# Gathering rows of x for 36 of 391 chain steps during stage one of a graph network kernel

### Which function is being tuned?

```python
h = relu(layernorm(x))                                  # L0 input, 3125 x 256
hp = relu(h @ W_pool.T + b_pool)
m = hp[src] * edge_weight                               # 50000 x 256
neigh = segment_max(m, dst)                             # 0 where a node has no edge
x = x + h @ W_self.T + b_self + neigh @ W_neigh.T + b_neigh
h = relu(layernorm(x))                                  # input of the second layer
x = x + L1_gnn(h, src, dst, edge_type, ...)             # attention per edge type, sums per node
```

### Which lines change?

Every tenth group of 4 steps from group 12 on, 9 groups or 36 steps in all, is no longer gathered from hp. The Pool gathers the same edges' rows of x (an input) while stage one runs; it loads the list of sources itself for that. VectorE makes their mean and variance, for 7 groups inside stage one's loop and for 2 at the first chain steps. The 7 groups are put aside in DRAM (`xg_d`) and read back one at a time by the sync engine. Beside the chain ScalarE makes the layer norm and relu of these rows, TensorE turns them and multiplies by W_pool, adds the bias, and ScalarE's relu writes the finished rows where the chain takes them. The self products now have one PSUM buffer instead of two, and the rings of one-hot tiles have 7 places instead of 9. In the chain `e_at` puts the steps of group n at 40n plus a fixed number; for n = 0 the first number counts.

```diff
+    XQ0, XQS, NX = 12, 10, 9
+    XQ = [XQ0 + XQS * n for n in range(NX)]
+    GQ = [q for q in range(NGJ) if q not in XQ]
+    assert XQ[-1] < NGJ - 1 and GJ * D == 1024
...
+    xg_d = nc.dram_tensor("xg_d", [(NX - 2) * P, GJ * D], fp32, kind="Internal").ap()
...
+        xr = [sbt(f"xr{r}", [P, GJ * D], fp32, chains) for r in range(2)]
+        est = sbt("est", [P, NX * GJ * 6], fp32, chains)
+        emv = sbt("emv", [P, NX * GJ * 2], fp32, chains)
+        ers = sbt("ers", [P, NX * GJ], fp32, chains)
+        enb = sbt("enb", [P, NX * GJ], fp32, chains)
+        est3 = est[:, :].rearrange("p (t c) -> p t c", c=6)
+        emv3 = emv[:, :].rearrange("p (t c) -> p t c", c=2)
+
+        def edge_stats(eng, n, rows, done):
+            for k in range(GJ):
+                ins = eng.bn_stats(est3[:, n * GJ + k, :], rows[:, k * D:(k + 1) * D])
+            ins.then_inc(done, 1)
+
+        def edge_means(eng, n, done):
+            for k in range(GJ):
+                ins = eng.bn_aggr(emv3[:, n * GJ + k, :], est3[:, n * GJ + k, :])
+            ins.then_inc(done, 1)
+
+        RINGE = 3
+        rows_in_of = [nc.alloc_semaphore(f"edge_rows_in{r}") for r in range(RINGE)]
+
+        def edge_order(n):
+            return (n - 2) % NX
+
+        def edge_rows_in(n):
+            o = edge_order(n)
+            return rows_in_of[o % RINGE], 16 * GJ * (o // RINGE + 1) + (16 * 3 if o % RINGE == 0 else 0)
...
+                def store_edges(n):
+                    eng.wait_ge(*edge_rows_in(n + 2))
+                    eng.dma_start(xg_d[n * P:(n + 1) * P, :], xs[n][:, :]).then_inc(xs_out, 16)
+
+                store_edges(0)
                 for i in range(NG):
+                    if i + 1 < NX - 2:
+                        store_edges(i + 1)
...
+                most = (P - 1) * CH
+                rows_of = A["src"][0:most].rearrange("(p e) -> p e", e=CH)
+                eng.wait_ge(src_set, 1)
+                eng.dma_start(chain_src[0:WIN, :], rows_of[0:WIN, :]).then_inc(rows_in_of[0], 16)
+                eng.dma_start(chain_src[WIN:P - 1, :], rows_of[WIN:P - 1, :]).then_inc(rows_in_of[0], 16)
+                eng.dma_start(chain_src[P - 1:P, 0:CL], A["src"][most:E].rearrange("(p e) -> p e", p=1)).then_inc(rows_in_of[0], 16)
...
+                def edge_rows(n, to):
+                    if edge_order(n) >= RINGE:
+                        eng.wait_ge(*edge_rows_in((n - RINGE) % NX))
+                    sem = edge_rows_in(n)[0]
+                    for k in range(GJ):
+                        j = XQ[n] * GJ + k
+                        eng.indirect_dma_start(to[:, k * D:(k + 1) * D], None, A["x"],
+                                               bass.IndirectOffsetOnAxis(ap=chain_src[:, j:j + 1], axis=0)).then_inc(sem, 16)
+
+                eng.wait_ge(rows_in_of[0], 16 * 3)
+                for n in range(2, NX):
+                    edge_rows(n, xs[n - 2])
+                for n in range(2):
+                    edge_rows(n, xr[n])
...
+                eng.memset(chain_src[:, :], 0).then_inc(src_set, 1)
                 eng.memset(x[:, (NT - 1) * D:NT * D], 0.0).then_inc(x_pad, 1)
-                eng.memset(chain_src[:, :], 0)
...
+                    if 1 <= i <= NX - 2:
+                        n = i + 1
+                        eng.wait_ge(*edge_rows_in(n))
+                        edge_stats(eng, n, xs[n - 2], est_made)
+                        eng.wait_ge(est_made, 2 * n - 3)
+                        edge_means(eng, n, est_made)
...
-            node_hot = s2("node_hot", [P, BJ * WIN], bf16, 9)
-            win_hot = s2("win_hot", [P, BJ * NT], bf16, 9)
...
+            zrow = first_state[0:1, :]
+            esd = s("esd", [P, NX * GJ], fp32)
+            xT = wraw[:, 2 * D:6 * D]
+            node_hot = s2("node_hot", [P, BJ * WIN], bf16, 7)
+            win_hot = s2("win_hot", [P, BJ * NT], bf16, 7)
...
-            X_ADD = X_MM + 44
-            B0, BS, RINGB = 72, 5, 9
+            X_ADD = X_MM + 22
+            B0, BS, RINGB = 72, 5, 7
+            E_VAR, E_ROOT, E_NB = 2, 6, 9
+            EST_VAR, EST_NB = 5, 6
+
+            def e_at(n, first, later):
+                return first if n == 0 else (XQ[n] - XQ0) * GJ + later
+
+            E_H, E_TURN, E_COPY, E_MM, E_RELU = ([e_at(n, a, b) for n in range(NX)] for a, b in
+                                                 ((12, -6), (14, -4), (22, 14), (24, 16), (34, 34)))
...
             def row_at(j):
-                return gath[j // GJ % RINGG][:, j % GJ * D:(j % GJ + 1) * D]
+                to = xr[XQ.index(j // GJ) % 2] if j // GJ in XQ else gath[slot_of(j // GJ)]
+                return to[:, j % GJ * D:(j % GJ + 1) * D]
...
+                    n = at(q, XQS * GJ // HJ * 2 - 3, XQS * GJ // HJ, NX - 2)
+                    if n is not None:
+                        eng.wait_ge(gw_ready, (XQ[n] + 1) * GJ)
+                        wait(eng, xr_load, 16 * n)
+                        eng.dma_start(xr[n % 2][:, :], xg_d[n * P:(n + 1) * P, :]).then_inc(xr_load, 16)
...
-                for q in range(NGJ):
-                    if q >= RINGG:
-                        eng.wait_ge(gw_ready, (q - RINGG + 1) * GJ)
+                for n, q in enumerate(GQ):
+                    if n >= RINGG:
+                        eng.wait_ge(gw_ready, (GQ[n - RINGG] + 1) * GJ)
                     for j in range(q * GJ, min(CH, (q + 1) * GJ)):
                         eng.indirect_dma_start(row_at(j), None, hp_d[:, :],
-                                               bass.IndirectOffsetOnAxis(ap=chain_src[:, j:j + 1], axis=0)).then_inc(got[q % RINGG], 16)
+                                               bass.IndirectOffsetOnAxis(ap=chain_src[:, j:j + 1], axis=0)).then_inc(got[slot_of(q)], 16)
...
-                    if j % GJ == 0:
-                        eng.wait_ge(got[q % RINGG], (q // RINGG) * (16 * GJ) + 16 * min(GJ, CH - q * GJ))
+                    if j % GJ == 0 and q in XQ:
+                        eng.wait_ge(ehp_ready, XQ.index(q) + 1)
+                    elif j % GJ == 0:
+                        eng.wait_ge(got[slot_of(q)], (GQ.index(q) // RINGG) * (16 * GJ) + 16 * min(GJ, CH - q * GJ))
...
+                    if j in E_H:
+                        n = E_H.index(j)
+                        if n == 0:
+                            eng.wait_ge(est_done, EST_NB)
+                        if n >= 2:
+                            eng.wait_ge(xr_load, 16 * (n - 1))
+                        for k in range(GJ):
+                            t = n * GJ + k
+                            row = xr[n % 2][:, k * D:(k + 1) * D]
+                            ins = eng.activation(row, row, ACT.Relu, scale=ers[:, t:t + 1], bias=enb[:, t:t + 1])
+                        ins.then_inc(eh_ready, 1)
+                    if j in E_COPY:
+                        eng.wait_ge(eT_ps, E_COPY.index(j) + 1)
+                        eng.activation(xT, bank(4, 2), ACT.Copy).then_inc(eT_ready, 1)
+                    if j in E_RELU:
+                        n = E_RELU.index(j)
+                        eng.wait_ge(emm_ready, n + 1)
+                        eng.activation(xr[n % 2][:, :], bank(4, 2), ACT.Relu).then_inc(ehp_ready, 1)
...
+                def turn_edges(n):
+                    if n >= 1:
+                        eng.wait_ge(ehp_ready, n)
+                    eng.wait_ge(eh_ready, n + 1)
+                    for k in range(GJ):
+                        for hf in range(2):
+                            c = k * D + hf * P
+                            ins = eng.transpose(bank(4, 2)[:, c:c + P], xr[n % 2][:, c:c + P], ident[:, :])
+                    ins.then_inc(eT_ps, 1)
+
+                def edge_product(n):
+                    eng.wait_ge(eT_ready, n + 1)
+                    for k in range(GJ):
+                        to = bank(4, 2)[:, k * D:(k + 1) * D]
+                        for hf in range(2):
+                            eng.matmul(to, xT[:, k * D + hf * P:k * D + hf * P + P], wpT[:, hf * D:(hf + 1) * D], start=hf == 0, stop=False)
+                        ins = eng.matmul(to, ones[0:1, :], pool_row, start=False, stop=True)
+                    ins.then_inc(emm_ready, 1)
...
+                    if j < 2:
+                        eng.wait_ge(*edge_rows_in(j))
+                        edge_stats(eng, j, xr[j], est_done)
+                        eng.wait_ge(est_done, 2 * j + 1)
+                        edge_means(eng, j, est_done)
```

More of the change, by code:

```diff
@@ L126, in gnn_two_layers @@
         ones = sbt("ones", [P, P], fp32, chains)
+        wpT = sbt("wpT", [P, 2 * D], fp32, chains)
+        xr = [sbt(f"xr{r}", [P, GJ * D], fp32, chains) for r in range(2)]
[20 more added lines that the diff above has]
+            return rows_in_of[o % RINGE], 16 * GJ * (o // RINGE + 1) + (16 * 3 if o % RINGE == 0 else 0)
         def hT_of(i):
@@ L142, in sem @@
                 return first_sems[-1]
-            wpT = s("wpT", [P, 2 * D], fp32)
+            xs = s2("xs", [P, GJ * D], fp32, NX - 2)
```

(92 more changed lines are left out.)

### What did one profiled run look like?

How to read it: one execution, slowest core, us unless ns; L and a number is a source line. 1 busy time by engine, 2 the same in 40 slices (tenths; PEclk the granted TensorE clock), 3 DMA queues, 4 the chain that set the end, 5 groups by cost and what they waited for, 6 DMA issues and landing times. The chain is left out here.

```text
span 1282.9 us, 18519 instructions
## 1 busy us (share of the span) xinstructions
PE 902.3 (70%) x4921; PEld 707.4 (55%) x4921; DVE 898.2 (70%) x2620; ACT 602.0 (47%) x1486; POOL 831.9 (65%) x868
## 2 busy tenths in 40 slices
PE   7622255452225111079998999999999999999994
PEld 6511133232215110058876777777777777777783
DVE  6477476576566644445767888888888888888868
ACT  6433333333333333313345566566556556655554
POOL 0277777777777777755167777777777777777212
PEclk9865555555555555589999999999999999999998
DMA  6568666866666566634666777777777777777242
GB/s 160 135 196 285 203 220 209 313 225 203 230 209 203 204 212 222 206 113 136 167 196 203 230 231 231 231 231 233 242 231 233 231 231 233 236 233 231 82 112 86
DMA packets 100772, 263.56 MB, mean 205 GB/s; under 512 B 21094, under 2 KB 42117, under 8 KB 94530
## 3 DMA queue, kind: packets, MB, share of 16 engines
q0 software_dynamic: 53856, 164.87, 42.7%
q1 hardware_dynamic: 45026, 95.76, 22.2%
q10 hardware_dynamic: 1792, 1.75, 0.5%
HBM read 192.92 MB, written 68.25 MB: 204 GB/s over the span
## 5 line engine op out<-in xcount | busy, mean ns | idle before, releaser
L675 POOL DMA_INDIRECT gath<-hp_d,chain_src x391 | 371.3, 950 | 169.3 <-issue 166.3
L1362 POOL DMA_INDIRECT gbuf<-pm_d,srcs x350 | 336.2, 961 | 119.1 <-issue 102.9
L901 DVE SCALAR_TENSOR_TENSOR hist<-hist,smask,ps 128x256 f32<-128x256 f32 x390 | 186.8, 479 | 197.4 <-ACT ps L717 186.2
L717 ACT ACTIVATE ps<-gath,chain_w 128x256 f32<-128x256 f32 x391 | 164.2, 463 | 320.5 <-DMA gath<-hp_d,chain_src 302.4
L1589 ACT ACTIVATE ps<-ps 128x512 f32<-128x512 f32 x210 | 122.1, 582 | 192.1 <-PE ps L1497 192.1
L1497 PE MATMUL ps<-gbuf,ident 128*128 128x256 f32 x700 | 210.1, 382 | 0.0
L1495 PE MATMUL ps<-qw,halves 128*128 x1254 | 206.1, 273 | 4.1 <-DVE qw L1695 4.1
L1758 DVE TENSOR_TENSOR acc<-ps,acc 112x272 f32 x418 | 182.1, 436 | 11.8 <-PE ps L1519 10.3
L820 PE MATMUL ps<-win_hot,node_hot 128*112 128x28 bf16 x391 | 44.4, 254 | 194.3 <-DVE win_hot L988 194.3
L1519 PE MATMUL ps<-gbuf,placed 128*112 128x272 f32 x700 | 174.7, 393 | 1.2 <-ACT placed L1608 1.2
L1779 DVE CUSTOM_DVE_ANT_0 gbuf<-ps,w2b 128x256 f32<-128x256 f32 x350 | 133.7, 419 | 49.0 <-ACT ps L1589 49.0
(11 more groups left out here) (285 smaller groups left out, 1318.9 us busy)
## 6 DMA issues: line engine op xcount, KB each, us to landing
hist_d<-hist SPq DMA_DIRECT2D x48, 1024.0 KB, 4.6
gath<-hp_d,chain_src POOLq DMA_INDIRECT x391, 2.8
wn<-node_row_d SPq DMA_DIRECT2D x26, 224.0 KB
key<-node_row_d SPq DMA_DIRECT2D x26, 224.0 KB, 3.4
gbuf<-pm_d,srcs POOLq DMA_INDIRECT x350, 3.8
hb_d<-gbuf SPq DMA_DIRECT2D x7, 448.0 KB, 3.2
qw<-hb_d SPq DMA_DIRECT2D x7, 448.0 KB, 9.2
pm_d<-gbuf SPq DMA_DIRECT2D x3, 1024.0 KB, 4.6
```

Source lines behind the costliest of these rows:

```text
L675: eng.indirect_dma_start(row_at(j), None, hp_d[:, :], bass.IndirectOffsetOnAxis(ap=chain_src[:, j:j + 1], axis=0)).then_inc(got[q % RINGG] ...
L717: eng.activation(weighted_at(j), row_at(j), ACT.Copy, scale=chain_w[:, j:j + 1]).then_inc(gw_ready, 1)
L901: eng.scalar_tensor_tensor(out=state_at(j), in0=state_at(j - 1) if j else first_state[:, :], scalar=smask[:, j:j + 1], in1=weighted_at(j), ...
L1362: eng.indirect_dma_start(gath3(g % RING)[:, k, 0:2 * D], None, pm_d[:, :], bass.IndirectOffsetOnAxis(ap=srcs[:, g * SG + k:g * SG + k + 1] ...
```

### What were the times without the change?

| what | value |
| --- | --- |
| time, median of 3 runs | 1284.34 us (1284.11 to 1284.95) |
| the profiled execution: time, span | 1284.79 us, 1282.9 us |
| indirect gathers of the chain, whole span | 391, 371.3 us busy |
| indirect gathers of the second layer (gbuf) | 350, 336.2 us busy |
| last step of the chain ends | 549.1 us |
| busy share of the span: TensorE, VectorE, ScalarE, Pool | 70%, 70%, 47%, 65% |

### Did it help?

New time over old: 0.9746, so faster.

The changed kernel takes 1251.89 us (median of 4 runs, 1251.68 to 1252.90) against 1284.64 us measured beside it (1284.11 to 1285.64). The ratio is 0.9746, with a 95% interval of 0.9729 to 0.9763, or 32.75 us less. The profiled execution has a span of 1250.2 us, against 1282.9 us.

What follows compares the result with a forecast made beforehand. The prediction took the Pool's gathers, one per 1.25 us, to pace the chain. From 1284.3 us it took 45 us for 36 fewer gathers and added 7 us for a later barrier: 1246 us, range 1239 to 1260 us.

Steps and rivals of the forecast that it cites:

- What paces the chain: In the chain: the Pool starts one gather every 1.25 us, so 36 fewer gathers save 45 us.
- The work beside the chain is free: In the chain: nine groups' layer norms, transposes and products fit, with VectorE busy 62%, TensorE 44%, DMA share 0.69.
- The later start: Stage one's end: 36 gathers need 45 us, end near 56 us, and the barrier opens perhaps 7 us later.
- the prediction's second reason: Stage one's loop: VectorE waits there for each group, also given as a reason for the barrier's 7 us delay.
- Behind the chain nothing was to change: After the chain: nothing changes, so the sum has no term for it.
- The named way to a slower kernel: In the chain: DMA or VectorE holds 1.25 us a step, late barrier remains, 1291 us; slower by over 0.2%: chance 0.03.

### Why was the prediction right in direction and in size, and where it missed?

**The main cause.** The kernel is 32.75 us faster because the Pool issues 36 gathers fewer while the chain runs. With the 36 gathers put back into the chain and all other work of the change kept, the kernel took 1297.17 us, 45.3 us more than the changed one. The row of chain gathers is 443.8 us long instead of 489.4 us, in both at 1.25 us a gather.

**What paces the chain.** The prediction said that the Pool's issue sets the chain's speed, one gather per 1.25 us, and that 36 fewer are worth 45 us. The row became 45.6 us shorter. This held in every kernel with 355 chain gathers (443.3 to 444.0 us from the first to the last) and, with 391, in the kernel before and the one with the gathers put back (489.4 and 489.2 us). The Trainium skill, "Perfetto Trace Analysis", section "What DMA-bound means", lists the DMA sequencer as one of the limits, an issuing engine solid with DMA slices. The traces agree but for short gaps: the Pool is busy 0.95 us in every 1.25 us, with 0.30 us of issue between two gathers, while DMA as a whole is at a share of 0.75 in the middle of the chain.

**The work beside the chain is free.** The prediction said that VectorE, ScalarE, TensorE and DMA have room for the layer norms, transposes and products that make the 36 rows. The row of 391 gathers is 489.2 us long with this work and 489.4 us without. The room on TensorE was nearly used up, though: from 140 to 300 us it is busy 88% of the time instead of 44%, and the prediction put no number on what the work adds there.

**The later start: the step that was too small.** The 36 gathers moved into stage one, and the barrier at its end, where all engines wait for each other, opens later for it. The prediction gave 7 us for this, as an estimate; the chain starts 9.9 us later. It had the Pool's row in stage one about right (begin at 9 to 12 us, which it took from no row, end near 56 us; measured 11.3 and 56.2 us), and it said that the gathers land a few us later. But 7 us leave only 3.3 us between the row's end and the first chain gather; the landing and the change of stage took 6.0 us. The Trainium skill, "Perfetto Trace Analysis", section "DMA Instruction — SWDGE (GPSIMD)", says that the recorded end of such a transfer is when its descriptors are written, not when its data has moved. The traces agree: a gather's record is 0.95 us long, and the last gather of x lands 4.2 us after its issue. The Pool is the last engine at the barrier, 4.8 us after the record of that gather has ended (61.0 us); the sync engine has been there since 59.1 us.

The 9.9 us can be split. With the gathers, statistics and stores of stage one taken out, 1.3 us remain; with all of them but the last 8 gathers it is 5.8 us; those 8 add the last 4.0 us. Taking out VectorE's statistics alone gave nothing back (first chain gather at 62.5 us), so the prediction's second reason, that VectorE waits for each group in its loop, is not what sets the barrier in the changed kernel. By the traces it comes next, though: VectorE's work for the groups ends its own part of stage one 4.9 us later, and with the last 8 gathers taken out the barrier opens 3.2 us after the last relu of hp, which waits for VectorE (at 54.04 us; 49.49 us with no part in stage one).

**The end of the chain: a term that was not in the sum.** The last step of the chain ends 9.9 us after the last gather starts, where it was 7.4 us. In the trace ScalarE begins the last three rows 6.5 us after the last gather's record ends instead of 3.9 us, so the rows land later. Each of the four variants, all with the new work beside the chain, has a longer end too (8.6 to 9.4 us). That the last stores of the chain's states collide with these gathers fits the trace (the store of 384 KB beside them takes 6.5 us to land instead of 4.3 us), but it was not tested, and the cause stays open.

Together: -45.6 + 9.9 + 2.5 = -33.2 us in the trace, where the prediction had -45 + 7 = -38 us. Behind the chain nothing was to change, and it took 0.5 us more. The named way to a slower kernel, a chain held at 1.25 us a step by DMA or VectorE, did not occur: the time per gather stayed the Pool's 1.25 us.

### What carries over to other kernels?

When an engine's instruction issue paces a long stage, count its instructions and move some into a stage where that engine is idle. Here each one moved was worth its whole issue time, 45.3 us for 36, and the work that replaced them cost nothing beside the chain, even with TensorE busy 88% of the time. Price the move at its other end as well: count the moved row up to the landing of its last transfer and the barrier behind it, here 6.0 us past the last record, and not up to its last issue. The last 8 of the 36 gathers bring 8 x 1.25 = 10 us in the chain and cost 4.0 us at the barrier, because other work holds the barrier 4.0 us earlier when they are gone. The Pool now comes last there, so, as an estimate that was not run, a further group of 4 would save 5 us in the chain and lengthen the row in stage one by the same 5 us.

### What did the runs show of the hardware that was not expected?

An indirect gather of 128 rows of 1 KB kept its 1.25 us at every DMA share seen here: at 0.84 in stage one it is 0.95 us busy and 0.30 us of issue, as at 0.69 in the chain of the kernel before. What changed was the time to landing, whose median in the chain went from 2.8 us to 3.6 us.

TensorE's granted clock stayed at 0.50, the lower of its two levels (1.2 of 2.4 GHz), from 140 to 300 us although the profile has it busy 88% of that stretch, twice as much as before; in stage one, with 28 of 40 us busy, it was granted 0.97. The extra work on TensorE thus did not bring the faster clock with it.
